# Output stage of a landmark attention: heads in pairs on row tiles, units one after the other

### Which function is being tuned?

```python
x = x + conv(group_norm(x))                       # first half of the kernel
t = _to_tokens(x)                                 # (32, 256, 128), 8 heads of 16, 64 landmarks
q_l, k_l = mean of q, k over each 4 tokens
attn1 = softmax(q @ k_l^T)                        # 256 x 64 per image and head
attn2 = softmax(q_l @ k_l^T)                      # 64 x 64
attn3 = softmax(q_l @ k^T)
out = attn1 @ pinv(attn2, 6 iterations) @ (attn3 @ v)
out = (out + depthwise_conv(v)) @ w_out + b_out
t = t + x * omega + out
# then a small network of 7 layers on nibbles decoded from layernorm(t):
h = x_ge
for i in range(7):
    h = einsum('bspd,ed->bspe', h, W[i]) + b[i]   # relu but for the last
result = clip(round(h[..., RESULT]), 0, 15)
t = t + layernorm(t) + 2 * one_hot(result) * mask
```

### Which lines change?

The heads are taken in pairs (32 channels). Keys are spread over two heads only (`klp`, by the mask `hpar`, which says whether a channel's head is even or odd), and the similarities of a whole unit are 16 matmuls of 32 rows and 128 columns: four tiles of tokens, and for each the four pairs on four row tiles, each pair into a bank of its own (4 to 7). So the maximum, the exponential, the transposes, the copy, the product and the normalization each take one pair of heads of four token tiles at a time. A unit now uses all four banks, and the second unit's similarities (slot 7) come after the first unit's output has been read from its bank in `add_y`. The slots of the steps move with that. The last layer's results are computed on four column tiles with three columns each in place of one matmul with the weights repeated to 96 columns. POOL takes its additions in another order.

```diff
         et = sb("et", [P, 2, PU, D])
         wblk = sb("wblk", [P, 2, PU, OW])
-        klblk = sb("klblk", [P, 2, 2, HEADS, LM])
+        klp = sb("klp", [P, 2, 2, 2, LM])
         b_q = sb("b_q", [P, 2, UC])
-        e1 = sb("e1", [P, 2, 2, HEADS * LM])
-        e1t = sb("e1t", [P, 2, 2, HEADS * LM])
-        mx1 = sb("mx1", [P, 2, 2, HEADS])
-        ri = sb("ri", [P, 2, UT, PAIRS, 2])
+        e1 = sb("e1", [P, PAIRS, UT * 2 * LM])
+        e1t = sb("e1t", [P, PAIRS, UT * P])
+        mx1 = sb("mx1", [P, PAIRS, UT * 2])
+        ri = sb("ri", [P, 2, PAIRS, UT, 2])
         o_t = sb("o_t", [P, 2, UT, C])
         o_c = sb("o_c", [P, 2, UC])
         t2 = sb("t2", [P, 2, UT, C])
@@ -1085,24 +1086,28 @@
         s_os = sem("out_stored")
         s_z = sem("b_zeroed")
         s_zp = sem("net_zeroed")
+        s_ty = sem("projection_added")
+        s_seen = sem("results_read")
 
         GROUPS = NU // 2
         SLOTS = 4 * ITERS
 
 
-        SIM = ((0, 1, 4, 5), (0, 1, 4, 5))
+        SIM = (0, 7)
+        CHUNK = ((0, 0, 1, 1), (7, 7, 8, 8))
         EXP, TRANSPOSE, ATTN_COPY, ATTN, NORM_O = 1, 2, 2, 3, 3
-        O_SLOT, PROJECT, ADD_Y, NORM = (10, 10), (11, 11), (11, 12), (14, 14)
-        DECODE, FEATURES = 15, 17
+        O_SLOT, PROJECT, ADD_Y, NORM = (5, 12), (6, 13), (6, 13), (9, 15)
+        DECODE, FEATURES = 16, 17
         NET = (18, 19, 20, 21, 22, 23)
 
-        def tile_at(un, slot, step=0):
-
-            return [t for t in range(UT) if SIM[un][t] + step == slot]
+        def pair_at(un, slot, step=0):
+
+            return [p for p in range(PAIRS) if CHUNK[un][p] + step == slot]
 
         quarter = [(q // 2, slice(PAIRS * (q % 2), PAIRS * (q % 2) + PAIRS)) for q in range(4)]
         ps_p = bank[0:4]
         ps_b = [bank[4:6], bank[6:8]]
+        ps_k = bank[4:8]
 
         def block_halves(full):
 
...
@@ -1190,34 +1195,36 @@
                         if q % 2 == 1:
                             between(2 + q // 2)
 
-                def sim1(g, un, t):
-                    if t == 0:
-                        eng.wait_ge(s_ql2[un], g * 16 + 16)
-                        eng.wait_ge(s_kb[un], g + 1)
-                    if t == 1:
-
-                        nth(eng, s_sub[un], g, UT, 0)
-                    if t >= 2:
-                        nth(eng, s_on[un], g, UT + 1, t - 2)
-                    eng.matmul(ps_b[un][t % 2][:, :], b_q[:, un, t * P:(t + 1) * P], klblk[:, un, t // 2, :, :],
-                               start=True, stop=True).then_inc(s_sm[un], 1)
-
-                def attn1_by_landmark(g, un, t):
-                    nth(eng, s_e1[un], g, UT, t)
-                    for p in range(PAIRS):
-                        ins = eng.transpose(ps_b[un][t % 2][:, p * P:(p + 1) * P], e1[:, un, t % 2, p * P:(p + 1) * P],
-                                            ident[:, :])
+                def sim1(g, un):
+                    eng.wait_ge(s_ql2[un], g * 16 + 16)
+                    eng.wait_ge(s_kb[un], g + 1)
+                    if un == 1:
+                        nth(eng, s_ty, g, 2, 0)
+                    elif g > 0:
+                        eng.wait_ge(s_seen, g)
+                    for t in range(UT):
+                        for p in range(PAIRS):
+                            r = slice(p * CT, (p + 1) * CT)
+                            ins = eng.matmul(ps_k[p][:, t * P:(t + 1) * P], b_q[r, un, t * P:(t + 1) * P],
+                                             klp[r, un, t // 2, :, :], start=True, stop=True, skip_group_check=True)
+                            if t == UT - 1:
+                                ins.then_inc(s_sm[un], 1)
+
+                def attn1_by_landmark(g, un, p):
+                    nth(eng, s_e1[un], g, PAIRS, p)
+                    for t in range(UT):
+                        ins = eng.transpose(ps_k[p][:, t * P:(t + 1) * P], e1[:, p, t * P:(t + 1) * P], ident[:, :])
                     ins.then_inc(s_t1[un], 1)
 
-                def attn1_w(g, un, t):
-                    nth(eng, s_t1c[un], g, UT, t)
-                    if t == 0:
+                def attn1_w(g, un, p):
+                    nth(eng, s_t1c[un], g, PAIRS, p)
+                    if p == 0:
                         eng.wait_ge(s_wb[un], g + 1)
-                    for p in range(PAIRS):
+                    for t in range(UT):
                         for j in range(P // CT):
-                            rows = slice(p * P + j * CT, p * P + (j + 1) * CT)
-                            ins = eng.matmul(ps_b[un][t % 2][j * CT:(j + 1) * CT, p * OW:(p + 1) * OW],
-                                             e1t[:, un, t % 2, rows], wblk[:, un, (t // 2) * PAIRS + p, :],
+                            rows = slice(t * P + j * CT, t * P + (j + 1) * CT)
+                            ins = eng.matmul(ps_k[p][j * CT:(j + 1) * CT, t * OW:(t + 1) * OW], e1t[:, p, rows],
+                                             wblk[:, un, (t // 2) * PAIRS + p, :],
                                              start=True, stop=True, skip_group_check=True)
                     ins.then_inc(s_o[un], 1)
 
...
@@ -1257,19 +1264,22 @@
                     nth(eng, s_hc[half], g, LAYERS - 1, LAYERS - 2)
                     src = (ha, hb)[(LAYERS - 2) % 2]
                     for t in range(HALF):
-                        ins = eng.matmul(ps_b[half][1][:, t * WIDE:(t + 1) * WIDE], src[:, half, t * P:(t + 1) * P],
-                                         wide(fwl[:, :]), start=True, stop=True, skip_group_check=True)
+                        for j in range(P // CT):
+                            rows = slice(t * P + j * CT, t * P + (j + 1) * CT)
+                            ins = eng.matmul(ps_b[half][1][j * CT:(j + 1) * CT, t * PACK:(t + 1) * PACK],
+                                             src[:, half, rows], fwl[:, :], start=True, stop=True,
+                                             skip_group_check=True)
                     ins.then_inc(s_hl[half], 1)
 
                 def output(g, slot):
 
                     for un in range(2):
-                        for t in tile_at(un, slot):
-                            sim1(g, un, t)
-                        for t in tile_at(un, slot, TRANSPOSE):
-                            attn1_by_landmark(g, un, t)
-                        for t in tile_at(un, slot, ATTN):
-                            attn1_w(g, un, t)
+                        if slot == SIM[un]:
+                            sim1(g, un)
+                        for p in pair_at(un, slot, TRANSPOSE):
+                            attn1_by_landmark(g, un, p)
+                        for p in pair_at(un, slot, ATTN):
+                            attn1_w(g, un, p)
                         if slot == O_SLOT[un]:
                             o_by_channel(g, un)
                         if slot == PROJECT[un]:
...
                         if q % 2 == 1:
                             between(2 + q // 2)
 
-                def exp1(g, un, t):
-                    nth(eng, s_sub[un], g, UT, t)
-                    eng.activation(e1[:, un, t % 2, :], e1[:, un, t % 2, :], ACT.Exp).then_inc(s_e1[un], 1)
-
-                def copy_attn1(g, un, t):
-                    nth(eng, s_t1[un], g, UT, t)
-                    eng.activation(e1t[:, un, t % 2, :], ps_b[un][t % 2][:, :], ACT.Copy).then_inc(s_t1c[un], 1)
+                def exp1(g, un, p):
+                    nth(eng, s_sub[un], g, PAIRS, p)
+                    eng.activation(e1[:, p, :], e1[:, p, :], ACT.Exp).then_inc(s_e1[un], 1)
+
+                def copy_attn1(g, un, p):
...
                         if q % 2 == 1:
                             between(2 + q // 2)
 
-                def less_max(g, un, t):
-                    src = ps_b[un][t % 2][:, :].rearrange("p (h m) -> p h m", h=HEADS)
-                    mx = mx1[:, un, t % 2, :]
-                    nth(eng, s_sm[un], g, UT, t)
+                def less_max(g, un, p):
+                    src = ps_k[p][:, :].rearrange("p (n m) -> p n m", m=LM)
+                    mx = mx1[:, p, :]
+                    nth(eng, s_sm[un], g, PAIRS, p)
                     sim[un].done(eng.tensor_reduce(mx, src, AX.X, ALU.max))
-                    eng.tensor_tensor(e1[:, un, t % 2, :].rearrange("p (h m) -> p h m", h=HEADS), src,
-                                      mx.rearrange("p (h o) -> p h o", o=1).broadcast_to([P, HEADS, LM]), ALU.subtract)\
+                    eng.tensor_tensor(e1[:, p, :].rearrange("p (n m) -> p n m", m=LM), src,
+                                      mx.rearrange("p (n o) -> p n o", o=1).broadcast_to([P, UT * 2, LM]), ALU.subtract)\
                        .then_inc(s_sub[un], 1)
 
-                def norm_o(g, un, t):
-                    src = ps_b[un][t % 2][:, 0:PAIRS * OW].rearrange("p (k c) -> p k c", c=OW)
-                    nth(eng, s_o[un], g, UT, t)
-                    steps_o.done(eng.reciprocal(ri[:, un, t, :, :], src[:, :, 2 * D:2 * D + 2]))
+                def norm_o(g, un, p):
```

(70 more changed lines are left out.)

### What did one profiled run look like?

The page is one execution under the profiler, slowest core; times in us unless marked ns, Lnnn a source line. Parts: engine busy times, 40 slices in busy tenths (PEclk is TensorE's granted clock), DMA queues, the critical chain, the costliest instruction groups (busy, mean ns, idle before and its releaser), DMA issues.

```text
span 953.5 us, 34970 instructions
## 1 busy us (share of the span) xinstructions
PE 811.6 (85%) x14618; PEld 580.7 (61%) x14618; DVE 613.5 (64%) x2279; ACT 430.2 (45%) x937; POOL 316.1 (33%) x497
## 2 busy tenths in 40 slices
PE   3169888898899879799899899899999998998975
PEld 2045555555656554597767667767767768767552
DVE  3147686777777742478757666666667577487452
ACT  0024453455445451255445546545545545555433
POOL 1334454655655720200600701502403404206114
PEclk9679998999999979899999999999999999999987
DMA  4422232222322210201011010010010010010000
GB/s 136 106 56 57 58 82 74 67 55 76 89 55 69 78 57 1 67 1 47 3 29 41 3 46 25 4 46 25 2 47 25 2 46 25 2 47 3 23 2 22
DMA packets 86052, 40.54 MB, mean 43 GB/s; under 512 B 56748, under 2 KB 77740, under 8 KB 85932
## 3 DMA queue, kind: packets, MB, share of 16 engines
q1 hardware_dynamic: 85932, 38.80, 15.0%
HBM read 15.46 MB, written 15.21 MB: 32 GB/s over the span
## 4 chain that ended last, share of the span: by engine, by line
PE 40%; DVE 14%; POOL 2%; issue 1%; SPq 0%; ACT 0%; DVEq 0%; DMA 0%; POOLq 0%
PE psum L1163 19%; PE psum L1253 6%; PE psum L1202 4%; PE psum L1208 4%; PE psum L1219 2%; POOL o_t L1598 2%; DVE dt L1408 2%; PE psum L1249 1%; PE psum L1260 1%; DVE e L1436 1%; DVE mx L1435 1%; DVE bst L1455 1%; DVE st L1397 1%; DVE t L1452 1%; PE psum L1233 1%
## 5 line engine op out<-in xcount | busy, mean ns | idle before, releaser
L1163 PEld LDWEIGHTS psum<-dt,s2c 64*64 64x64 f32 x3072 | 114.1, 134 | 43.4 <-issue 43.3
L1163 PE MATMUL psum<-dt,s2c 64*64 64x80 f32 x3072 | 127.3, 233 | 15.0 <-DVE et L1410 15.0
L1315 ACT ACTIVATE s2c<-psum 128x256 f32<-128x256 f32 x192 | 73.8, 384 | 139.4 <-PE psum L1163 137.4
L1163 PE MATMUL psum<-st 64*64 64x80 f32 x3072 | 127.5, 235 | 2.0 <-DVE st L1426 1.4
L1163 PEld LDWEIGHTS psum<-st 64*64 64x64 f32 x3072 | 115.8, 137 | 18.0 <-issue 15.7
L1597 POOL TENSOR_TENSOR seen<-ones 128x1 f32<-128x1 f32 x16 | 3.1, 194 | 372.2 <-DVE o_t L1444 372.2
L1408 DVE SCALAR_TENSOR_TENSOR dt<-st,psum 128x256 f32<-128x256 f32 x192 | 79.2, 412 | 34.4 <-ACT s2c L1315 34.3
L1322 ACT ACTIVATE st<-psum 128x256 f32<-128x256 f32 x160 | 59.8, 384 | 54.0 <-PE psum L1163 52.3
L496 PE MATMUL psum<-pad,wconv 64*64 64x256 f32 x1152 | 78.1, 416 | 0.0
L1202 PE MATMUL psum<-klblk,b_q 128*128 128x512 f32 x128 | 68.2, 636 | 10.2 <-DVE e L1436 10.2
L891 ACT ACTIVATE e<-psum,nm 128x256 f32<-128x256 f32 x128 | 50.2, 475 | 56.6 <-DVE nm L753 56.2
(11 more groups left out here) (198 smaller groups left out, 1604.9 us busy)
## 6 DMA issues: line engine op xcount, KB each, us to landing
xs<-in_x SPq DMA_DIRECT2D x16, 256.0 KB, 3.6
q_dram<-qsb SPq DMA_DIRECT2D x16, 256.0 KB, 2.0
v_all<-v_s SPq DMA_DIRECT2D x16, 256.0 KB, 3.6
y_all<-y_s SPq DMA_DIRECT2D x16, 256.0 KB, 3.5
a_dram<-a_st SPq DMA_DIRECT2D x16, 256.0 KB, 3.4
aw<-a_dram SPq DMA_DIRECT2D x64, 64.0 KB, 2.4
b_q<-q_dram SPq DMA_DIRECT2D x16, 256.0 KB, 2.8
out<-fin SPq DMA_DIRECT2D x8, 512.0 KB, 3.3
```

Source lines behind the costliest of these rows:

```text
L1163: ins = eng.matmul(ps_p[q][r, i * SG:(i + 1) * SG], lhs[r, un, pr.start + i, 0:LM], rhs[r, un, pr.start + i, :], start=True, stop=True, sk ...
L1315: eng.activation(s2c[:, un, pr, :], src[:, :, 0:LM], ACT.Copy, scale=0.25).then_inc(s_s2, 1)
```

### How fast was the old version?

| what | value |
|---|---|
| time, median of 3 runs | 957.75 us (952.91 to 958.09) |
| the profiled execution, its time | 955.19 us |
| the profiled execution, its span | 953.5 us |
| busy share of the span | PE 85%, PEld 61%, DVE 64%, ACT 45%, POOL 33% |
| chain that ended last | PE 40%, DVE 14%, POOL 2% |
| one turn, first product to first product | 628.07 to 695.84 us |
| maximum of a tile, DVE L1435 | 681 ns |
| subtraction of a tile, DVE L1436 | 692 ns |
| exponential of a tile, ACT L1328 | 628 ns |
| copy of a tile's transposes, ACT L1332 | 593 ns |
| normalization of a tile, DVE L1443 and L1444 | 202 and 291 ns |
| addition of the residual, POOL L1598 | 1272 ns |
| two quarters of a product, PE L1163, from the first matmul to the last one's end | 1.32 us |
| decode up to the features, DVE L1478 to L1490 | 674.73 to 676.63 us |

### What was expected?

PE, busy for nearly all of each 67.8 us turn, was taken as the bound, following the chain PE, DVE, ACT, PE. Seven turns 2 us longer (14) plus 3 for the last, on 957.75, gave 975; forecast 973 us, range 945 to 990.

### Did it help?

Slower: a run takes 1.0% more time than it did.

The kernel after the change takes 968.61 us in the median of nine runs (961.83 to 975.13), the kernel before 957.10 us (952.91 to 959.70): ratio 1.010, 95% interval 1.0067 to 1.0133. It is slower by about 1%, 11.5 us between the medians.

The account below looks back on a forecast made before the run.

Parts of the forecast that it names:

- cheap similarities: Similarities on PE, some 8 us a turn, become two lots of 1 us; with waits on DVE, up to 7 us saved.
- iteration 0 stays on DVE: Start of each turn: DVE's 5.5 us of maxima and subtractions, then ACT's exponentials and copies, still set the pace.
- level after iteration 2: Running balance within a turn against the old order: 2 us ahead after iteration 1, level after iteration 2.
- 3 us behind at the features: Later in the turn: 3 us behind at the features, 2 us longer at the end after 1 us from the results.
- slots 5, 12 and 17: PE waits in each turn: about 2 us and 1.5 us for output normalization and POOL addition, some 2.5 us for decode.
- new idle stretches invite the low clock: PE's clock, already 0.72 where it idled before decode, may fall likewise after new idle time; no size given.
- the results give back 1 us a turn: The last layer's results on PE, 1.58 us a turn, shrink by about 1 us.
- the last group costs 3 us net: Last turn, alone, units in series: 27 us from first similarity to last projection become about 31, 3 us net of results.
- The other side: Waits in slots 5, 12 and 17 stay hidden, 4 us a turn stay won, time 930 us; chance of faster 0.24.

### Why the prediction held

**The main cause.** The change takes matmul work off PE (busy for 440.1 us in the seven turns before, 403.0 after, 5.3 us less a turn), and yet the turns do not get shorter (67.5 us on average before, 68.3 after), because PE now waits for DVE and the engines behind it: in a turn at full clock 4.9 us for exponentials that wait for DVE's maxima and subtractions, 2.6 us for the decode, 2.1 us for the addition to the output on POOL, 11.1 us in all where it was 4.1. Without the maxima on DVE the changed kernel takes 932.2 us and the old one 943.4; with them it is 968.6 against 957.1. So it is DVE's work, and where the new order puts it, that swallows the gain. Two things make it slower and not just level. The wait for the decode leaves the clock at its lower level in four of seven turns, some 1.5 us each. And in the last group, which runs alone, the two units go one after the other and much of it at the lower clock, 5.6 us; that is read from the traces, and no run isolates it. No run tried the new order of POOL's additions by itself either.

**That cheap similarities are up to 7 us a turn of PE's time: right as work, not as time.** A unit's 16 matmuls on four row tiles took 1.17 us (I had 1), against 3.96 us for the same similarities before, and between two turns at full clock PE lost 6.0 us of work in all. As time it is nearly nothing: with each similarity cut to a quarter and the old order kept, the kernel took 958.7 us against 956.9. A turn of it was 1.9 us shorter at full clock, but in five of the six turns with the cut the clock fell and took that back. The Trainium skill, TensorEngine Tiling (Array Packing), Performance Considerations, warns that tiling speeds up TensorE but not the emptying of PSUM, which may become the bottleneck; the trace agrees, with DVE's subtractions at 692 ns each before and after.

**That iteration 0 stays on DVE and gains little: right.** 15.77 us before, 15.06 after. What the sum did not have as a term is the largest wait of the new order: PE waits for exponentials 3.1 us in iteration 0 and 1.9 us in iteration 2.

**That the turn would be level after iteration 2, 3 us behind at the features and 2 us longer at its end: right in direction, mis-sized.** It was 3.1 us ahead after iteration 1 (I had 2), 2.0 ahead after iteration 2 and 0.4 behind at the features (0.8 against a turn before the change at full clock, whose features come 48.55 us in). The seven turns together cost 5.7 us instead of 13 to 14. The 2.6 us between 3 and 0.4 are mostly found: the wait for POOL in iteration 1 was 1.1 us shorter than forecast, iteration 2 gave back 1.1 us where I had 2, and the wait for POOL in iteration 3 was 0.3 us shorter. In iteration 2 a part is that I added mean times of rows: 681 and 692 ns, 1.37 us, for maximum and subtraction, and 593 ns for each copy. On the chip instructions of one engine start before the record of the last one ends: one pair started 1.32 us after the other, and two copies took 1.06 us. For one unit's four pairs and four copies that is about 0.5 us; what the rest is stays open.

**That PE would wait 2 us for the first unit's output, 1.5 us for the second's and 2.5 us for the decode (slots 5, 12 and 17): the last is right, the second nearly, the first was twice too long.** The turn shown has 0.9 us and 1.2 us of waits for POOL and 2.57 us for the decode. With the features read from a tile that needs no decode the kernel took 947.0 us, 21.6 us less; with the decode one slot earlier the wait was 1.5 us and the kernel took 960.2 us.

**That new idle stretches invite the low clock: right, but not in the sum.** The row taken for it (granted clock 0.72 in 673.79 to 677.02 us of the kernel before) has PE busy throughout; the idle time, 1.98 us, stood ahead of the product that came before this stretch. In the changed kernel the product behind the features took 2.40 us at a granted clock of 0.57 and 1.32 us at full clock. Four turns with it are some 6 us, as much as all seven turns lost; without it, by this estimate, the turns would be level with those before. So the part of the loss that was forecast from the order's waits alone is not there: these waits use up what PE saves, and the clock behind one of them, named but left out of the sum, is what made the turns longer.

**That the results give back 1 us a turn: too large.** PE was busy with them for 0.74 us instead of 1.58, but the old kernel with this part alone had turns 0.6 us shorter. That kernel came from 956.6 to 948.6 us, since its last group, too, was 2.5 us shorter.

**That the last group costs 3 us net: too small.** From its first similarity to the end of its last projection it took 34.3 us (909.03 to 943.28) where I had 31, after 27.3 before. I left out the clock there: the transposes of the exponentials of both units took 1.12 us for four instead of 0.66, and the second unit's similarities 2.09 us instead of 1.17. Net of the results it was 5.6 us.

**The time.** 973 us was forecast and 968.6 measured. That they lie so close is in part luck: seven turns that I made 8 us too long and a last group that I made 3 us too short partly cancel, and 3.7 us of the difference of the two profiled executions lie ahead of the first turn, where nothing was forecast. The other side, 930 us with the waits hidden, failed on those waits: 11.1 us in a turn were not hidden.

### What carries over to other kernels?

Before packing the matmuls of a kernel whose PE is busy nine tenths of the time, ask what releases them: here PE's work fell by 5.3 us a turn and the turns grew by 0.8, since the vector engine's chain per tile kept its length and moved to where nothing else hid it. When an order must change to buy the packing (more banks at once, so units in series), list for each step the distance in slots to what it waits for, and keep long chains ahead of it. Of these only the decode was tried: one slot in one number was worth some 9 us here. Take a change apart: the half that needed no new order was worth 8.1 us alone.

### What did the hardware show that I had not expected?

- In these traces the lower clock cost time where PE was what others waited for. Before the change turns took 67.71 us with the granted clock at 1.00 and 67.77 us at 0.97, since the slow products (3.30 us instead of 2.43) stood ahead of a wait for the decode; after it, behind that wait, the same lower level cost some 1.5 us a turn.
- The same instructions with the same gap of about 2.5 us ahead of them ran at 0.57 in some turns and at 1.00 in others. What decides between the two no run here shows.
- Matmuls of three columns on four column tiles went at 15 ns for each record (24 records in 0.37 us), those of 128 columns on four row tiles at 37 ns (32 in 1.17 us). The trace has two records for each of these float32 matmuls.
